# Eight-core pre-norm attention and gated-FFN kernel: two batches normalised and split by natural tiles, values first

## What was changed

The first two batches now go the same way, tile by tile (128 tokens x 512 features, 16 tiles). For each tile VectorE subtracts the mean and multiplies by the scale (tile_norm), ScalarE rounds to the high part (tile_high), GpSimd subtracts it for the low part (tile_low), TensorE turns both (tile_turn), and VectorE or ScalarE copies the turned tile out of PSUM in turn (tile_copy); the two parts lie in a ring of four places. Before, the first batch's tiles were centred and scaled in two ScalarE operations, and their low parts came from VectorE; the second batch went by chunks. The second batch's transposed loads, its moments through DRAM and its centring, scaling and splitting by chunks are gone; its tokens are loaded at the start in places of their own. The values' weights are loaded and split first, and the first batch's values are computed as soon as a tile is there, ahead of the keys. Tiles 8 and 9 are made in the prologue, tiles 10 to 15 at units 0, 1, 2, ... of the main part as listed, and the turns are at units 0 to 13. In the third batch the statistics stand at units 4 to 10 (6 to 12 before), the moments at 11 and 14 (12 and 16), the first two chunk loads at 3 and 7 (2 and 4), and the first two chunks at 17 and 19 (19 and 21); the loads of its other two chunks, six units behind those, stand at 23 and 25 (25 and 27), and their use stays at 27 and 29.

```diff
-THIRD_STATS_AT, THIRD_LATER, THIRD_CHUNKS_AT = (6, 7, 11, 12), 10, (19, 21, 27, 29)
-SECOND_AT = {-2: (("center", 0), ("scale", 0), ("center", 1), ("center", 3)),
-             -1: (("chunk_high", 0), ("scale", 1), ("remainder", 0), ("center", 2)),
-             0: (("chunk_high", 1), ("scale", 2), ("remainder", 1), ("scale", 3)), 1: (("chunk_high", 2), ("remainder", 2)),
-             2: (("chunk_high", 3),), 3: (("remainder", 3), ("fill_ones", None))}
+THIRD_STATS_AT, THIRD_MOMENTS_AT, THIRD_CHUNKS_AT, THIRD_LOADS_AT = (4, 6, 8, 10), (11, 14), (17, 19, 27, 29), (3, 7)
+TILES = 2 * TT
+RING = 4
+MOMENTS = ((0, 2), (2, 4), (4, 6), (6, 8), (8, 12), (12, 16))
+SECOND_TILES_AT = {10: 1, 11: 3, 12: 5, 13: 7, 14: 9, 15: 11}
+SECOND_TURNS_AT = {8: 0, 9: 1, 10: 3, 11: 5, 12: 7, 13: 9, 14: 11, 15: 13}
+SECOND_QUERIES_AT, SECOND_QUERIES_LOW_AT, SECOND_STACK_AT = 15, 16, (16, 20)
...
+    def make_tile(i):
+        add("tile_norm", i)
+        add("tile_high", i)
+        add("tile_low", i)
+    def turn_tile(i):
+        add("tile_turn", i)
+        add("tile_copy", i)
+    def value_tile(t):
+        for part in range(2):
+            add("values_in", 0, t, part)
...
-    add("keep_busy", 33)
+    add("keep_busy", 26)
...
+    add("tile_moments", 0)
     add("token_stats", 0, 1)
-    add("first_moments", 0)
+    make_tile(0)
+    add("weight_low", 0)
+    add("tile_moments", 1)
+    make_tile(1)
     add("token_stats", 0, 2)
-    add("weight_low", 0)
-    first_split(0, 4)
-    add("first_low", 0)
-    add("first_low", 1)
+    add("tile_turn", 0)
+    add("keep_busy", 3)
+    add("tile_copy", 0)
+    make_tile(2)
+    add("tile_moments", 2)
+    turn_tile(1)
+    make_tile(3)
     add("token_stats", 0, 3)
-    add("first_low", 2)
-    add("first_low", 3)
-    add("first_moments", 1)
-    first_turns(0, 4)
+    add("tile_moments", 3)
+    value_tile(0)
+    make_tile(4)
+    turn_tile(2)
+    add("values_low", 0, 0)
+    value_tile(1)
...
-    add("second_chunks")
...
-            add("moments_out", 1)
-            add("moments_in", 1)
...
-            if n == 0:
-                second_batch(u)
+            second_tiles(unit_index(n, u))
...
-        first_parts = v[:, 0:TT * HL * E].rearrange("p (t l e) -> p t l e", t=TT, l=HL)
-        xt_second = v[:, v_half + 2 * EC * E:v_half + 2 * EC * E + 2 * 2 * T].bitcast(F32).rearrange("p (e t) -> p e t", e=2)
-        w_parts = [w_in_v[:, :, :, E:2 * E], w_in_v[:, :, :, 0:E], w_in_v[:, :, :, 2 * E:3 * E], w_o1[:, :, :, :]]
+        xs_second = [place[:, :].rearrange("p (k e) -> p k e", k=TT // 2) for place in (xt, moments)]
+        ring = [piece_parts[:, 0], piece_parts[:, 1], parts[:, :, :],
+                turned[:, :, :, :].rearrange("p l e q -> p l (e q)")]
+        w_parts = [w_in_v[:, :, :, 2 * E:3 * E], w_in_v[:, :, :, E:2 * E], w_in_v[:, :, :, 0:E], w_o1[:, :, :, :]]
...
-                if b == 1:
-                    for s in range(2):
-                        sp.wait_ge(first_low[s], pair + 1)
...
-                load_chunk(1, 0)
-                load_chunk(1, 1)
                 sp.dma_start(p32[:, 1, :, 0:OWN], a["mask_t"]).then_inc(mask_loaded, 16)
                 sp.dma_start(piece[:, :], a["mask_q"]).then_inc(mask_loaded, 16)
-            def first_low_(t):
-                if t % 2:
-                    load_tokens(1, t // 2)
+                for pair in range(TT // 2):
+                    load_tokens(1, pair)
...
+                if chunk_index(b, e) < 2:
+                    sp.wait_ge(tile_low, TT + 2 * (e + 1))
...
+            def tile_turn(i):
+                use = USE["tile_turn", i]
                 take(use)
                 pe.wait_ge(made, MADE_FIRST)
-                pe.wait_ge(first_low[t % 2], t // 2 + 1)
-                turn_parts(use, lambda l, e: first_parts[:, t, l, e * P:(e + 1) * P])
+                pe.wait_ge(tile_low, i + 1)
+                turn_parts(use, lambda l, e: ring[i % RING][:, l, e * P:(e + 1) * P])
...
-                    pe.wait_ge(w_done, 3)
-                xn_until(b, 2 * part + 1)
+                    pe.wait_ge(w_done, 1)
+                if b >= 2:
+                    pe.wait_ge(xn_done, chunk_index(b, 2 * part + 1) + 1)
+                else:
+                    pe.wait_ge(tile_copied[t % 2], (b * TT + t) // 2 + 1)
...
-            def first_center(t):
-                act.wait_ge(moments_done, t // (TT // 2) + 1)
-                nc.scalar.activation(xs_first[:, t], xs_first[:, t], ACT.Identity, bias=minus_mean[:, t:t + 1]
-                                     ).then_inc(first_centered, 1)
-            def first_high_(t):
-                act.wait_ge(first_centered, t + 1)
-                nc.scalar.activation(first_parts[:, t, 0], xs_first[:, t], ACT.Copy, scale=token_moments[:, 1, t:t + 1]
-                                     ).then_inc(first_high, 1)
-            def first_copy(t):
-                if t % 2:
+            def tile_high_(i):
+                act.wait_ge(tile_normed, i + 1)
+                if i >= RING:
+                    filled(USE["tile_turn", i - RING])
+                nc.scalar.activation(ring[i % RING][:, 0], tokens_of(i), ACT.Copy).then_inc(tile_high, 1)
...
+            def tile_low_(i):
+                pool.wait_ge(tile_high, i + 1)
+                nc.gpsimd.tensor_tensor(ring[i % RING][:, 1], tokens_of(i), ring[i % RING][:, 0], ALU.subtract
+                                        ).then_inc(tile_low, 1)
...
-            def first_low_(t):
-                dve.wait_ge(first_high, t + 1)
-                nc.vector.scalar_tensor_tensor(first_parts[:, t, 1], xs_first[:, t], token_moments[:, 1, t:t + 1],
-                                               first_parts[:, t, 0], ALU.mult, ALU.subtract).then_inc(first_low[t % 2], 1)
...
+            def tile_norm(i):
+                dve.wait_ge(moments_done, next(k for k, (first, last) in enumerate(MOMENTS) if i < last) + 1)
+                nc.vector.tensor_scalar(tokens_of(i), tokens_of(i), tile_moments[:, 0, i:i + 1], tile_moments[:, 1, i:i + 1],
+                                        ALU.subtract, ALU.mult).then_inc(tile_normed, 1)
...
-            def center(b, e):
-                if not shared(b) or e % 2:
-                    return
-                dve.wait_ge(xt_first_loaded[e], 16)
-                dve.wait_ge(moments_loaded, 16 * b)
-                after(nc.vector.tensor_tensor(chunk_at(b, e), chunk_at(b, e), moments_v[:, 0], ALU.subtract))
...
-            def remainder(b, e):
-                if not shared(b) or e % 2 == 0:
-                    return
-                k = chunk_index(b, e)
-                dve.wait_ge(xn_high, k + 1)
-                dve.wait_ge(xn_done, k)
-                nc.vector.tensor_tensor(xn_v[:, b, 1, e], chunk_at(b, e), xn_v[:, b, 0, e], ALU.subtract).then_inc(xn_done, 1)
```

More of the change, by code:

```diff
@@ L121, in normalisation @@
         start = (b - 2) * NG * UNITS
-        later = start + (THIRD_LATER if b == 2 else 0)
         chunks = THIRD_CHUNKS_AT if b == 2 else CHUNKS_AT
+        moments = THIRD_MOMENTS_AT if b == 2 else (MOMENTS_OUT_AT, MOMENTS_IN_AT)
+        loads = THIRD_LOADS_AT if b == 2 else LOAD_FIRST_AT
         for pair, unit in enumerate(THIRD_STATS_AT if b == 2 else STATS_AT):
             put(start + unit, "token_stats", b, pair)
-        put(later + MOMENTS_OUT_AT, "token_moments", b)
-        put(later + MOMENTS_IN_AT, "moments_in", b)
+        put(start + moments[0], "token_moments", b)
+        put(start + moments[1], "moments_in", b)
         for e, first in enumerate(chunks):
-            put(start + (LOAD_FIRST_AT[e] if e < 2 else chunks[e - 2] + LOAD_AFTER), "load_chunk", b, e)
+            put(start + (loads[e] if e < 2 else chunks[e - 2] + LOAD_AFTER), "load_chunk", b, e)
             for after, stage in CHUNK_STAGES:
@@ L145, in keys, with second_tiles @@
             add("keys", n, half, part)
[L147 to L162, removed]
+    def make_tile(i):
[8 more added lines that the diff above has]
+            add("values_in", 0, t, part)
+    def second_tiles(unit):
+        for i, at in SECOND_TURNS_AT.items():
+            if at == unit:
+                turn_tile(i)
+        for i, at in SECOND_TILES_AT.items():
+            if at == unit:
+                make_tile(i)
     add("first_loads")
@@ L166, in timeline @@
     add("shift_rows", 1)
+    add("fill_ones", 0)
     add("keep_busy", 20)
@@ L170, in timeline @@
     add("weight_turn", 0)
-    add("keep_busy", 33)
+    add("keep_busy", 26)
     add("weight_scale", 0)
     add("weight_high", 0)
+    add("tile_moments", 0)
     add("token_stats", 0, 1)
-    add("first_moments", 0)
+    make_tile(0)
+    add("weight_low", 0)
+    add("tile_moments", 1)
+    make_tile(1)
     add("token_stats", 0, 2)
-    add("weight_low", 0)
-    first_split(0, 4)
-    add("first_low", 0)
-    add("first_low", 1)
-    add("token_stats", 0, 3)
-    add("first_low", 2)
-    add("first_low", 3)
-    add("first_moments", 1)
-    first_turns(0, 4)
```

(152 more changed lines are left out.)

127 lines of the change are left out of this document (54 added, 73 removed).

## What the kernel has to compute

```python
x = L0_attn_query
qkv = layernorm(x) @ in_proj_weight.T          # 3 x 512 outputs
q, k, v = split(qkv); q = q / sqrt(32)
attn = softmax(where(causal, q @ k.T, -inf))   # per head
x = x + (attn @ v) @ out_proj_weight.T
# FFN on layernorm(x): for each row and time step t (the 8 "batches" are steps)
f, i = sigmoid(x_t @ wf.T + c @ uf.T + bf), sigmoid(x_t @ wi.T + c @ ui.T + bi)
g = tanh(x_t @ wc.T + c @ uc.T + bc)
c = f * c + i * g
x = x + tanh(x_t @ wo.T + c_final @ uo.T + bo)
```

## Where the time went without the edit

| | before |
|---|---|
| time, median of 3 runs | 802.39 us (800.97 to 809.14) |
| the profiled execution: its own time, and its span | 806.61 us, 804.4 us |
| span of the 8 cores | 792.8 to 804.4 us |
| busy: TensorE, VectorE, ScalarE, GpSimd | 735.4, 537.5, 463.6, 393.7 us |
| TensorE busy in 30-70, in 70-80, in 80-90 us | 38.57, 5.00, 4.13 us |
| VectorE busy in the same | 33.58, 9.97, 9.27 us |
| TensorE's granted clock in 30-80, in 80-90 us (share of full) | 1.00, 0.66 |
| TensorE busy in 120-140, 140-160, 160-180, 180-200 us | 17.52, 16.84, 18.37, 19.49 us |

### One profiled run, no edit

How to read it: one execution, slowest core, us unless ns; L and a number is a source line. 1 busy time by engine, 2 the same in 40 slices (tenths; PEclk the granted TensorE clock), 3 DMA queues, 4 the chain that set the end, 5 groups by cost and what they waited for, 6 DMA issues and landing times.

```text
span 804.4 us, 21283 instructions; the slowest of 8 cores (792.8 to 804.4 us)
## 1 busy us (share of the span) xinstructions
PE 735.4 (91%) x8327; PEld 466.1 (58%) x8327; DVE 537.5 (67%) x1241; ACT 463.6 (58%) x947; POOL 393.7 (49%) x379
## 2 busy tenths in 40 slices
PE   7997798899899999989999998999989989999992
PEld 3453454455455556545645555565544579999991
DVE  5889868667885978598678859765562408544445
ACT  3725466555665667677667757776764644332223
POOL 5148446655772875487567838744332343000003
PEclk9999899999999999999999999999998999999997
DMA  8755565665677475657756574545864340300002
GB/s 256 245 129 151 142 178 174 159 170 148 171 208 201 123 200 149 212 138 225 211 172 200 147 213 127 160 127 164 235 191 106 111 146 15 131 5 3 2 2 105
DMA packets 74659, 119.73 MB, mean 149 GB/s; under 512 B 26176, under 2 KB 37440, under 8 KB 72512
## 3 DMA queue, kind: packets, MB, share of 16 engines
q1 hardware_dynamic: 67072, 110.10, 47.4%
q10 hardware_dynamic: 7488, 8.27, 4.1%
HBM read 75.28 MB, written 14.74 MB: 112 GB/s over the span
## 4 chain that ended last, share of the span: by engine, by line
PE 55%; DVE 17%; ACT 7%; issue 7%; POOL 6%; DMA 3%; ACTq 3%; SPq 1%; POOLq 1%; DVEq 0%
PE ps L864 43%; PE ps L1030 4%; DVE xt L1570 4%; PE ps L1010 3%; ACTq L1249 2%; PE ps L981 2%; POOL xn L1425 2%; PE ps L975 2%; POOL pt L1432 2%; POOL xt L1415 1%; DVE kstage L1589 1%; DMA v<-x_dram 1%; ACT pt L1228 1%; ACT p L1231 1%; DVE unmaxed L1616 1%
## 5 line engine op out<-in xcount | busy, mean ns | idle before, releaser
L1432 POOL TENSOR_TENSOR pt<-p,pt 128x512 f16<-128x512 f32 (+7 forms) x256 | 212.9, 837 | 228.1 <-ACT p L1231 227.5
L864 PE MATMUL ps<-xn,w_in 128*128 128x512 f16 (+1 forms) x1152 | 210.7, 328 | 2.7 <-DVE v L1594 2.3
L864 PE MATMUL ps<-w_in,xn 128*128 128x512 f16 x768 | 186.2, 380 | 1.5 <-POOL xn L1425 1.4
L1228 ACT ACTIVATE pt<-ps,exp_scale 128x512 f16<-128x512 f32 (+7 forms) x256 | 128.4, 502 | 63.0 <-PE ps L1012 58.0
L864 PEld LDWEIGHTS ps<-xn,w_in 128*128 128x128 f16 x1152 | 89.0, 98 | 80.3 <-issue 14.9
L1231 ACT ACTIVATE p<-ps,exp_scale 128x512 f32<-128x512 f32 (+7 forms) x256 | 129.5, 506 | 8.5 <-POOL pt L1432 8.4
L1620 DVE CUSTOM_DVE_ANT_0 unmaxed<-ps,mask_q,mx_from 128x512 bf16<-128x512 f32 x128 | 93.5, 748 | 49.6 <-PE ps L981 48.3
L1030 PEld LDWEIGHTS ps<-v,pt 128*128 128x128 f16 x2048 | 95.1, 98 | 51.0 <-issue 5.5
L864 PEld LDWEIGHTS ps<-w_in,xn 128*128 128x128 f16 x768 | 72.7, 98 | 76.6 <-issue 1.7
L1030 PE MATMUL ps<-v,pt 128*128 128x65 f16 x2048 | 105.5, 194 | 3.9 <-POOL pt L1432 2.2
L1010 PE MATMUL ps<-qs,ks 128*128 128x128 f16 (+7 forms) x1024 | 78.5, 196 | 10.5 <-ACT qs L1214 7.7
(11 more groups left out here) (149 smaller groups left out, 956.3 us busy)
## 6 DMA issues: line engine op xcount, KB each, us to landing
ks<-kstage SPq DMA_DIRECT2D x264, 64.0 KB, 2.2
piece<-in_w_ff SPq DMA_DIRECT2D x64, 256.0 KB, 5.5
xt<-in_x_t SPq DMA_DIRECT2D x26, 512.0 KB, 5.9
xs<-in_x_nat SPq DMA_DIRECT2D x24, 512.0 KB, 6.3
ff_dram<-piece_parts SPq DMA_DIRECT2D x32, 256.0 KB, 5.7
ks<-kstage ACTq DMA_DIRECT2D x120, 64.0 KB, 2.3
moments<-moments_dram SPq DMA_DIRECT2D x7, 1024.0 KB, 8.6
pt<-in_x_nat SPq DMA_DIRECT2D x8, 512.0 KB, 10.2
```

What stands on the lines that cost most here:

```text
L864: last = nc.tensor.matmul(out, lhs(x, e), rhs(y, e), start=start and e == 0 and k == 0, stop=stop and e == EC - 1 and k == len(PASSES) - 1 ...
L1228: nc.scalar.activation(pt_v[:, u, 0, :, u * OWN:NQ], bank, ACT.Exp, scale=exp_scale[:, 0:1])
L1432: nc.gpsimd.tensor_tensor(pt_v[:, u, 1, :, u * OWN:NQ], p32[:, count % 2, :, 0:NQ - u * OWN], pt_v[:, u, 0, :, u * OWN:NQ], ALU.subtract). ...
```

## Forecast, written ahead of the run

The prediction took the kernel, where the change acts, to be bound by VectorE and the waits it causes. Its terms, 12 + 3 + 3 - 5 = 13 us gained, gave 789.5 us, with a range of 780 to 798 us.

## Measured

Change in run time: +2.0%.

The changed kernel takes 819.27 us (median of 4 runs, 815.88 to 824.59) against 803.41 us for the kernel before beside it. The ratio is 1.0195, with a 95% interval of 1.0153 to 1.0237: about 16 us slower.

The account below looks back on a forecast made before the run.

Parts of the forecast that it names:

- VectorE is nearly full there and keeps most of its work, so I count only 3 us: Prologue: TensorE gets useful work sooner, but VectorE is nearly full and keeps most of its work; gain only 3 us.
- TensorE gets useful work sooner, since the values begin with the first tile.: Prologue: values start with the first tile instead of after the turns at 31 us; gain counted as 3 us.
- The eight added turns: TensorE: eight more turns at 0.62 us each cost 5 us, since the stretch behind is bound by TensorE.
- the 12 us of the first units: Between 70 and 90 us: TensorE's waits, mainly behind VectorE's wide operations, and slower-clocked matmuls; nearly all 12 us come back.
- 3 us from the third batch's earlier loads: On the chain: the third batch's last two chunks load two units sooner, saving 3 us of a 5.41 us wait.
- The other side: Prologue: TensorE waits 3 us for each first tile beyond the second; first scores 18 us later, kernel about 807.5 us.

## Review

### Why the prediction was wrong

I predicted 789.5 us, faster by 13 us; the kernel before took 803.4 us and the changed one 819.3 us. **The main cause of the outcome is the new order of the stages in the prologue.** With the same operations on the same engines, but the prologue's stages put back in their old order, the kernel took 802.2 us in place of 819.3 us; its idle matmuls and its moments by halves came back with it. With the second batch's natural tiles and everything else of the prologue as before, it took 799.8 us. The order acts in two places. Some 6 to 9 of the 17 us are one group: the output projection's weights are prepared behind the first maxima, and moving only these stages back ahead of them brought 809.7 us, mostly because GpSimd's 4.07 us low part no longer stands before tile 9. The larger part lies ahead of the queries: they are rounded at 57.2 us in place of 44.4 us, and at 45.7 us with the old order. There single tiles, weights and products alternate in the queues of four engines, and each engine stands behind a stage whose input comes from a stage that stands late in another queue; this is read from the trace, and which of these stages costs how much was not tried one by one.

Step by step:

- "VectorE is nearly full there and keeps most of its work, so I count only 3 us" for the prologue. **This step failed.** It took a full engine for the limit and asked only how much work moves. VectorE's work did not grow, its waiting did: from 30 to 70 us it was busy for 21.70 us in place of 33.58 us. The first scores came 16.6 us later, not 3 us sooner. What had to be read was the order of stages in each queue. The low part of the queries' weights, 2.34 us long, had its input at 43.5 us and started at 50.97 us, because the operation ahead of it in VectorE's queue waited 6.09 us. The Trainium skill, "PSUM — Partial Sum Buffer", section "Engine vs sequencer instructions", says that the queues of ScalarE, VectorE and GpSimd are strictly first in, first out; this trace agrees, by those 6.09 us. This one case cost TensorE only 1.00 us, as it had other work until 52.41 us. The 12.8 us by which the queries are late have several parts on the slowest core: waits of TensorE of 2.37 us (tile 1's low part), 2.64 us (the keys' weights) and 2.46 us (tile 7's turn), twelve matmuls of keys that took 5.28 us at the half clock in place of 2.75 us, and five value tiles ahead of the queries (60 matmuls) for 24 matmuls of keys that went behind them.
- "TensorE gets useful work sooner, since the values begin with the first tile." They did, at 20.33 us, where the kernel before began them behind the queries, at 44.26 us. But that work was not scarce. Between the rounding of the queries and the first scores stand twelve small transfers and the maxima, and in the kernel before TensorE does all eight value tiles in these 23.8 us; the changed kernel has three left there and needs 27.6 us. Missing cover is not the explanation, though: with all eight value tiles behind the queries, and the tiles still strung singly, that stretch took 33.4 us and the kernel 820.2 us; with six behind, 32.5 us and 826.5 us.
- The eight added turns were priced at 5 us, and the 12 us of the first units were to come back. The direction was right, the size was not: with the 3 us for the loads this makes 10 us gained behind the first scores, and the kernel with the old first batch and the natural second one gained 5.0 us (723.3 us in place of 728.3 us). There units 0 to 4 take 10.15 us in place of 20.39 us, and units 4 to 16 then 34.39 us in place of 27.35 us (medians of the cores). On the slowest cores 2.7 us of this second difference is more work of TensorE and 4.9 us more waiting, nearly all right before a turn, for operations of VectorE on keys and values and once for GpSimd's low part; so this stretch was not bound by TensorE alone. In the changed kernel units 0 to 4 take 15.36 us and units 4 to 16 34.50 us, so that even the net gain is used up, by the late output weights: 729.0 us from the first scores to the end.
- 3 us from the third batch's earlier loads: at most half of it is to be seen. The wait for such a load left the chain of seven cores, where it had been 3.7 to 5.4 us, but was 12.93 us on the slowest one; units 24 to 48, in which these chunks are used, take 58.0 us in the changed kernel and 57.7 us in the one with the old first batch, against 59.1 us before (medians of the cores). No run tested the loads alone.
- The other side was named with 807.5 us: values by tile make TensorE wait 3 us for each early tile beyond the second, the first scores 18 us later. The 18 us are near the measured 16.6 us by luck. TensorE waited 2.37 us for GpSimd's low part of tile 1, the turns of tiles 2 to 4 followed without a wait, and with this path kept in the old order the first scores lost 1.4 us. The time was too low, as it kept the gain of 10 us behind the first scores.
- The half clock was not in the sum. TensorE was granted 1.2 GHz for 13.7 to 30.7 us of the first 100 us, depending on the core, against 6.8 to 17.1 us before. Idle matmuls in three gaps brought it down to 10.2 to 17.1 us and the kernel to 817.8 us, no clear gain. It mostly accompanies the waits.

What stays open: which of the moves ahead of the queries (tiles singly in place of in blocks of four, moments by pairs, fewer idle matmuls, the values' weights first, the keys of the second group behind the queries) costs how much. Moving the values and their weights back alone brought the queries from 57.2 to 52.1 us and no time; the rest was put back only together.

### What to carry to other kernels

When stages are reordered over several engines with queues that are served in order, do not add up busy times; walk the queues. For each stage ask what stands ahead of it on its engine and when that can start, above all for a long operation that a distant consumer needs, such as the low part of a weight or a value for the main part. Then ask what the consumer would be doing meanwhile: a delay of 7.5 us in one queue cost TensorE 1.00 us. A preparation moved behind the prologue can come back as a wait on an engine that looked idle, as GpSimd's 4.07 us did.

### What the runs showed of the hardware

GpSimd and VectorE can slow each other. GpSimd's low part of a tile takes 1.16 us, here beside a reduction of VectorE; beside VectorE's low part of a weight (32.44 to 34.79 us) it took 2.87 us, in the changed kernel:

```profile
32.93 2.87 POOL L1419 TENSOR_TENSOR parts<-pt,parts 128x512 f16<-128x512 f32 x1 [3.35 <-ACT parts L1187]
36.83 1.16 POOL L1419 TENSOR_TENSOR turned<-pt,turned 128x512 f16<-128x512 f32 x1 [1.03 <-ACT turned L1187]
```

VectorE's timeline of the same kernel:

```profile
13.36 0.55 DVE L1520 TENSOR_SCALAR pt<-pt,tile_moments 128x512 f32<-128x512 f32 x1
...
32.44 2.35 DVE L1573 SCALAR_TENSOR_TENSOR w_in<-v,w_scale,w_in 128x2048 f16<-128x2048 f32 x1 [0.96 <-ACT w_in L1172]
34.71 1.38 DVE L1520 TENSOR_SCALAR pt<-pt,tile_moments 128x512 f32<-128x512 f32 x1
```

The normalisation of a tile right behind, while that GpSimd operation still ran, took 1.38 us in place of 0.55 us, while the low part of the weight itself was not slowed (2.35 us, against 2.34 us for the same operation with GpSimd idle). The Trainium skill, "GPSIMD Engine Reference", section "Specifications", says that the two share their SBUF interfaces and contend when VectorE has two SBUF inputs or works in a two-port mode; the trace agrees for the low part of the weight, which has two SBUF inputs; whether the normalisation, which has one, works in such a mode no run here shows. In the old order this sharing stayed cheap: the whole new share of the engines cost 2.4 us.
